# Straight-line rounds in two stages, key and query parts copied directly into the stack, and GpSimd's parts in another order

### Which function is being tuned?

```python
h = top_k_half(x, x @ score_proj) * sigmoid(score)       # 750 -> 375 tokens
h = h + attn_rel(layernorm(h))                           # 4 heads, relative positions
h = h + top2_of_8_experts(layernorm(h))                  # gelu experts
h = h + slice_attention(layernorm(h))                    # 8 heads, 64 slices
h = h + query_expert_attention(layernorm(h))             # below, the last stage

# query_expert_attention, per sequence (s = 375 tokens), 4 heads of 16, 4 query experts each
sx = x @ hl_w + hl_b
q[n, e] = sx[n] @ wq[n, e].T ; k[n] = sx[n] @ wk[n].T ; v[n] = sx[n] @ wv[n].T
att = softmax(q @ k.T * sqrt(16) + causal)               # 16 query sets against 4 key sets
out = att @ v  -> gated mix of the 4 experts -> two norms and a small 2-layer net -> head gate
```

### What was edited?

- `unrolled` is new. It calls `step(t, t % period)` for all rounds with constant arguments. It replaces `rounds` in all five engines of the first stage and in all five of the last one. `experts` and `slices` keep their loops. Nothing else changes in the first stage.
- The weights `w_heads` are laid out in another column order, so that the partitions of `parts` come out in the stack's order and one DMA can copy one part into its 16 rows. The DRAM tile `qk_dram` and its DMA go. The 12 copies now read `parts` in SBUF: the six that need only part 0 are issued when `hi_done` and the slot allow it, the other six after `parts_done`.
- ACT's `first_part` waits for `stacked` (all 12 copies of the previous sequence have landed) instead of `parts_stored`.
- POOL: `leave_rest(1, 2)` and `other_parts(1, 1)` move up to right behind `other_parts(1, 0)`, `other_parts(1, 2)` moves ahead of `take_norm_root(0)`, and before all of them POOL waits for `fx_ready` of `bs[5]` (`yield_port`).

```diff
--- before.py
+++ after.py
@@ -209,14 +209,14 @@
     wide[D, :, DH2] = 1.0
     k.add("w_sx_wide", wide.reshape(96, 128))
     k.add("w_sxT", np.concatenate([l["hl_w"].reshape(D, D), l["hl_b"].reshape(D, 1)], 1))
-    heads = z(D, 4, HE, 2, DH2)
+    queries, keys, values = z(D, 2, DH2, HE, 2), z(D, 1, 2, DH2, HE), z(D, 1, HE, 2, DH2)
     for n in range(HE):
         rows = slice(n * DH2, (n + 1) * DH2)
         for e in range(EE):
-            heads[rows, e % 2, n, e // 2] = l["wq"][n, e].T
-        heads[rows, 2, n, 0] = l["wk"][n].T
-        heads[rows, 3, n, 0] = l["wv"][n].T
-    k.add("w_heads", heads.reshape(D, 4, 128))
+            queries[rows, e % 2, :, n, e // 2] = l["wq"][n, e].T
+        keys[rows, 0, 0, :, n] = l["wk"][n].T
+        values[rows, 0, n, 0] = l["wv"][n].T
+    k.add("w_heads", np.concatenate([v.reshape(D, -1, 128) for v in (queries, keys, values)], 1))
     gw = z(128, EE, HE * EE)
     for n in range(HE):
         for e in range(EE):
...
@@ -284,6 +284,11 @@
             assert tally.n == per
     tally.base, tally.n = entry + count * per, 0
     for t in range(n - tail, n + lags):
+        step(t, t % period)
+
+
+def unrolled(step, lags, n, period=2, first=0):
+    for t in range(first, n + lags):
         step(t, t % period)
 
 
...
@@ -529,7 +534,7 @@
                 flat = s_dram.rearrange("(b c) p -> b (c p)", c=CI)
                 return flat[bass.ds(b, 1), :].to_broadcast((TP, N_IN))
 
-            rounds(sp, step, 5, Tally(own_sp), nb)
+            unrolled(step, 5, nb)
 
         @block.tensor
         def _(pe):
...
@@ -2206,21 +2211,21 @@
             return min(value, most) if isinstance(value, int) else value
 
         def sync(sp):
-            rows_of = qk_dram.rearrange("(a d) p i s -> p d a i s", d=DH2)
-            keys_of = qk_dram.rearrange("(h a d) p i s -> a p i d h s", a=2, d=DH2)
-
             def stack(b, slot):
 
                 wait(sp, e_ready, (b - 2) * NU)
                 wait(sp, stacked, b * 32 * len(q_parts))
-                sp.wait_ge(parts_done, (b + 1) * NP)
-                sp.dma_start(qk_dram, parts[:]).then_inc(parts_stored, 16)
-                sp.wait_ge(parts_stored, (b + 1) * 16)
-                for g, (qp, kp) in enumerate(zip(q_parts, k_parts)):
-                    rows = slice(g * DH2, (g + 1) * DH2)
-                    sp.dma_start(Q[rows, slot].rearrange("d (a i) s -> d a i s", i=2), rows_of[qp, :, :, 0:2]
-                                 ).then_inc(stacked, 16)
-                    sp.dma_start(K[rows, slot], keys_of[0, kp, 2]).then_inc(stacked, 16)
+                sp.wait_ge(hi_done, (b + 1) * NP)
+                for first in (True, False):
+                    for g, (qp, kp) in enumerate(zip(q_parts, k_parts)):
+                        rows = slice(g * DH2, (g + 1) * DH2)
+                        if (qp == 0) == first:
+                            sp.dma_start(Q[rows, slot].rearrange("d q s -> d (q s)"), parts[:, qp, 0:2, :]).then_inc(stacked, 16)
+                        if (kp == 0) == first:
+                            sp.dma_start(K[rows, slot].rearrange("d h s -> d (h s)"),
+                                         parts[0:DH2 * HE, kp, 2, :]).then_inc(stacked, 16)
+                    if first:
+                        sp.wait_ge(parts_done, (b + 1) * NP)
 
             def store(b, slot):
                 sp.wait_ge(h_ready, (b + 1) * 16)
...
@@ -2550,7 +2555,7 @@
                     scores_for_exp(bs[3], s[3], 23)
 
             slices_on[0](pe, EarlyTensor(fold, turn_input, project, project_values, project_plain))
-            rounds(pe, step, LAGS, own_x[0], nb, 3, first=2)
+            unrolled(step, LAGS, nb, 3, first=2)
 
         def scalar(act):
             def keep_input(b, slot):
...
@@ -2562,7 +2567,7 @@
             def first_part(b, slot, i):
                 act.wait_ge(p_ready, b * NP + i + 1)
                 if i == 0:
-                    wait(act, parts_stored, b * 16)
+                    wait(act, stacked, b * 32 * len(q_parts))
                 nc.scalar.copy(parts[:, 0, i, :], bank[:, in_bank(b, i), 0:S]).then_inc(hi_done, 1)
 
             def whole(b, slot, i):
...
@@ -3033,6 +3038,9 @@
                 nc.gpsimd.tensor_tensor(rooted[:], root[:].rearrange("p (a o) -> p a o", o=1).to_broadcast((TP, NT * HE, DH2)),
                                         gamma[:, i], ALU.mult).then_inc(root_done, 1)
 
+            def yield_port(b):
+                pool.wait_ge(fx_ready, b + 1)
+
             def step(r, par):
                 on, bs = [alive(r - i, nb) for i in range(LAGS + 1)], [r - i for i in range(LAGS + 1)]
                 s = [(par - i) % 3 for i in range(LAGS + 1)]
...
@@ -3040,9 +3048,12 @@
                     mask_context(bs[4], s[4], 0)
                 if on[5]:
                     take_root(bs[5], s[5], 0)
+                    yield_port(bs[5])
                 if on[1]:
                     leave_rest(bs[1], s[1], 1)
                     other_parts(bs[1], s[1], 0)
+                    leave_rest(bs[1], s[1], 2)
+                    other_parts(bs[1], s[1], 1)
                 if on[4]:
                     mask_context(bs[4], s[4], 1)
                     mask_context(bs[4], s[4], 2)
...
@@ -3051,17 +3062,13 @@
                 if on[4]:
                     mask_context(bs[4], s[4], 3)
                 if on[1]:
-                    leave_rest(bs[1], s[1], 2)
-                    other_parts(bs[1], s[1], 1)
+                    other_parts(bs[1], s[1], 2)
                 if on[0]:
                     take_norm_root(bs[0], s[0])
-                if on[1]:
-                    other_parts(bs[1], s[1], 2)
-                if on[0]:
                     leave_rest(bs[0], s[0], 0)
 
             slices_on[3](pool, EarlyGpsimd(clear, take_norm_root, leave_rest, other_parts))
-            rounds(pool, step, LAGS, own, nb, 3, first=2)
+            unrolled(step, LAGS, nb, 3, first=2)
 
         with nc.Block() as block:
             block.sync(sync)
```

More of the change, by code:

```diff
@@ L778, in step @@
                     scores(bs[3], s[3], 1)
-            rounds(pe, step, 5, Tally(own_pe), nb)
+            unrolled(step, 5, nb)
         @block.scalar
@@ L910, in step @@
                     keep_tokens(bs[2], s[2])
-            rounds(act, step, 5, Tally(own_act), nb)
+            unrolled(step, 5, nb)
         @block.vector
@@ L1156, in step @@
                     take_scores(bs[0], s[0])
-            rounds(dve, step, 5, own, nb)
+            unrolled(step, 5, nb)
         @block.gpsimd
@@ L1215, in step @@
                     take_root(bs[2], s[2])
-            rounds(pool, step, 5, own, nb)
+            unrolled(step, 5, nb)
 class Norm:
@@ L2113, in slices, with query_experts @@
         return tensor, scalar, vector, gpsimd
-def query_experts(k, ctx, qk_dram, out):
+def query_experts(k, ctx, out):
     nc, nb, F, B, W, bank = k.nc, k.nb, k.F, k.B, k.W, k.bank
@@ L2178, in query_experts @@
         folded, set_up, p_ready, v_ready, nz_ready, nz_done, v_kept = map(sem, ("folded", "set_up", "p", "v", "nz", "nz_done", "v_kept"))
-        hi_done, full_done, parts_done, parts_stored, stacked = map(sem, ("hi", "full", "parts", "parts_stored", "stacked"))
+        hi_done, full_done, parts_done, stacked = map(sem, ("hi", "full", "parts", "stacked"))
         m_ready, m_read, neg_ready, neg_turned, maxT_kept = map(sem, ("m", "m_read", "neg", "neg_turned", "maxT"))
@@ L2236, in step @@
                     store(r - LAGS, (par - LAGS) % 3)
-            rounds(sp, step, LAGS, own_x[2], nb, 3)
+            unrolled(step, LAGS, nb, 3)
             sp.wait_ge(stored, nb * 16)
@@ L2719, in scalar @@
             slices_on[1](act, EarlyScalar(keep_input, first_part, whole, keep_values))
-            rounds(act, step, LAGS, own_x[1], nb, 3, first=2)
+            unrolled(step, LAGS, nb, 3, first=2)
         def vector(dve):
@@ L2981, in vector @@
             slices_on[2](dve, EarlyVector(keep_folded, copy_tables, start_norm, apply_norm, not_zero))
-            rounds(dve, step, LAGS, own, nb, 3, first=2)
+            unrolled(step, LAGS, nb, 3, first=2)
         def gpsimd(pool):
@@ L3080, in one, with tower @@
     return h[:, bass.ds(b, 1), :].rearrange("p o f -> p (o f)")
-def tower(nc, nb, x, fpack, bpack, wpack, packs, s_dram, qk_dram, out):
+def tower(nc, nb, x, fpack, bpack, wpack, packs, s_dram, out):
     with ExitStack() as ctx:
@@ L3093, in tower @@
         with nc.cleanup_on_exit(), ExitStack() as c:
-            query_experts(k, c, qk_dram, out)
+            query_experts(k, c, out)
 def kernel(**inputs):
@@ L3111 @@
     out = nc.dram_tensor("out", (nb, S, D), F32, kind="ExternalOutput").ap()
-    qk_dram = nc.dram_tensor("query_key_parts", (128, 3, 3, S), BF16).ap()
     s_dram = nc.dram_tensor("scores", (nb * CI, TP), F32).ap()
-    tower(nc, nb, *args, (f, b, w), s_dram, qk_dram, out)
+    tower(nc, nb, *args, (f, b, w), s_dram, out)
     r = run_bass_kernel_spmd(nc, [arrays], core_ids=[0])
```

### Where does the old version spend its time?

One profiled execution on the slowest core, in us unless ns is written; L12 is line 12 of the kernel. 1 busy time (PEld: TensorE's weight loads), 2 busy tenths in 40 slices (PEclk: granted clock), 3 DMA queues, 4 the chain that ended last, 5 costly groups with the idle time before them and its releaser, 6 DMA issues.

```text
span 3388.6 us, 81043 instructions
## 1 busy us (share of the span) xinstructions
PE 3081.6 (91%) x24964; PEld 2193.7 (65%) x24964; DVE 2615.6 (77%) x7699; ACT 1817.5 (54%) x4484; POOL 1301.8 (38%) x1368
## 2 busy tenths in 40 slices
PE   0699999999999899998999998999999999999995
PEld 0588888888888634444777776666666666666663
DVE  4788888888888578886888865788777777778773
ACT  0355555555555445554766643555555555555552
POOL 1443444434344144441000022445445444444432
PEclk9999999999999989997888867999889989989996
DMA  4100000000000000000000013443333333333420
GB/s 140 35 22 22 14 21 14 21 20 15 21 14 8 1 1 0 0 0 1 1 0 0 0 28 58 71 66 64 59 59 59 58 59 60 70 57 63 68 36 4
DMA packets 74280, 110.98 MB, mean 33 GB/s; under 512 B 20105, under 2 KB 65481, under 8 KB 73577
## 3 DMA queue, kind: packets, MB, share of 16 engines
q1 hardware_dynamic: 72936, 106.85, 16.9%
q10 hardware_dynamic: 1024, 0.39, 0.0%
HBM read 76.01 MB, written 30.82 MB: 32 GB/s over the span
## 4 chain that ended last, share of the span: by engine, by line
PE 25%; issue 9%; POOL 6%; DMA 6%; DVE 5%; SPq 2%; ACT 1%; POOLq 0%; DVEq 0%; ACTq 0%
DMA qe_K<-query_key_parts 4%; PE psum L2329 3%; PE psum L1660 3%; PE psum L2315 2%; PE psum L2343 2%; POOL qe_root L3032 2%; PE psum L2302 2%; DMA query_key_parts<-qe_parts 2%; PE psum L2366 2%; PE psum L1689 2%; PE psum L1677 1%; SPq L2221 1%; PE psum L1731 1%; SPq L2223 1%; POOL qe_parts L3014 1%
## 5 line engine op out<-in xcount | busy, mean ns | idle before, releaser
L2782 DVE TENSOR_REDUCE qe_top<-psum 125x1 f32<-125x375 f32 (+2 forms) x896 | 500.8, 596 | 238.1 <-PE psum L2302 235.7
L2589 ACT ACTIVATE qe_E<-psum 125x375 f32<-125x375 f32 (+1 forms) x896 | 459.0, 531 | 285.1 <-PE psum L2302 261.0
L2302 PE MATMUL psum<-bconst 125*125 125x125 bf16 (+2 forms) x1792 | 491.3, 274 | 0.0
L625 PE MATMUL psum<-Q,K 96*125 96x125 f32 (+3 forms) x2304 | 404.5, 311 | 0.5 <-ACT E L836 0.4
L2315 PE MATMUL psum<-qe_K,qe_Q 96*125 96x375 bf16 (+2 forms) x1536 | 332.0, 300 | 59.4 <-DMA qe_K<-query_key_parts 32.3
L625 PEld LDWEIGHTS psum<-Q,K 96*125 96x125 f32 (+1 forms) x2304 | 334.3, 189 | 24.5 <-issue 1.2
L2329 PE MATMUL psum<-qe_Q,qe_K 97*125 97x375 bf16 (+2 forms) x1536 | 336.8, 299 | 2.4 <-ACT qe_E L2589 2.0
L1175 POOL TENSOR_TENSOR Q<-rot 64x375 f32<-64x375 f32 (+1 forms) x256 | 305.7, 1213 | 73.4 <-DVE rot L976 61.4
L836 ACT ACTIVATE E<-psum 125x500 f32<-125x500 f32 x384 | 226.2, 589 | 172.7 <-PE psum L645 169.5
L2315 PEld LDWEIGHTS psum<-qe_K,qe_Q 96*125 96x125 bf16 x1536 | 182.4, 148 | 167.1 <-DVE qe_top L2782 71.6
L2302 PEld LDWEIGHTS psum<-bconst 125*125 125x125 bf16 x1792 | 266.4, 149 | 9.8 <-issue 6.9
(11 more groups left out here) (341 smaller groups left out, 7199.7 us busy)
## 6 DMA issues: line engine op xcount, KB each, us to landing
qe_Q<-query_key_parts SPq DMA_DIRECT2D x192, 187.5 KB, 6.2
query_key_parts<-qe_parts SPq DMA_DIRECT2D x32, 843.8 KB, 3.6
s_row<-scores SPq DMA_DIRECT2D x32, 366.2 KB
qe_K<-query_key_parts SPq DMA_DIRECT2D x192, 46.9 KB, 6.6
x_tokens<-x SPq DMA_DIRECT2D x32, 187.5 KB
x_chunks<-x SPq DMA_DIRECT2D x4, 750.0 KB
E<-x SPq DMA_DIRECT2D x4, 750.0 KB
out<-qe_hout SPq DMA_DIRECT2D x32, 93.8 KB
```

Of the source, the lines that this page charges most:

```text
L625: nc.tensor.matmul(out[:, first * TP:(first + n) * TP].rearrange("p (o q) -> p o q", o=n), t.K[0:rows(h), par, h, jt * TP:(jt + 1) * TP], ...
L2302: return nc.tensor.matmul(out, B("ident_b")[0:TP, 0:TP], rhs, start=False, stop=True, skip_group_check=True)
L2589: nc.scalar.activation(E[:, e % 2, a:a + width], bank[0:TP, 4 + n % 2, 0:width], ACT.Exp).then_inc(e_done, 1)
L2782: nc.vector.tensor_reduce(dst, src, AX, ALU.max).then_inc(m_read, 1)
```

### How long did it take before?

| | before |
|---|---|
| time, median of 3 runs | 3391.55 us (3384.52 to 3399.00) |
| the profiled execution's own time | 3390.36 us |
| its span | 3388.6 us |
| PE busy | 3081.6 us, 91% |
| DVE busy | 2615.6 us, 77% |
| ACT busy | 1817.5 us, 54% |
| POOL busy | 1301.8 us, 38% |
| granted TensorE clock, mean | 0.92 |

### Faster or slower?

Faster: a run takes 5.6% less time than it did.

| | before | after |
|---|---|---|
| median, measured together (4 runs each) | 3395.28 us (3384.52 to 3429.60) | 3210.37 us (3198.64 to 3220.69) |
| ratio, 95% interval | | 0.9438 (0.9358 to 0.9518) |
| profiled execution, its span | 3390.36, 3388.6 us | 3219.86, 3218.1 us |

The change takes 5.6% off the time; the median is 5.4 us above the 3205 predicted.  After's four times lie at two levels, 3198.6 and 3200.9 or 3219.9 and 3220.7 us; the profiled execution is one of the upper level. The profile of before that is compared here is the one of the earlier trace rows. The median's nearness to the 3205 is partly luck: it is the middle of two levels, and none of the four times is closer than 4 us to it.

A forecast was written before the change was run, and what follows sets the result against it. PE was taken to bound the first stage, the parts' way through DRAM, with clock drops after stalls, the last. Savings 30 + 123 + 26 + 7 = 186 us off 3390.4 gave 3204, 3205 against the median; range 3180 to 3275.

The forecast's parts named there:

- first stage, 22 rounds: First stage written out: 22 rounds fall from 726.30 to 696.3 us at 31.65 each, saving 30 us (28 to 31).
- rounds 2 to 7: Last stage's early rounds, 222.6 us: less idle and slow-clock time, 26 us saved (18 to 32).
- rounds 8 to 31: Last stage's main rounds: from 967.7 us in all to 24 rounds of 35.2 us, 123 us saved.
- the rest: Last stage's remaining 164.8 us: 2.24 us before round 33 and a low-clock stretch behind it, 7 us saved.
- A full round: Last-stage round: 36.00 less 0.75 for `fx` and 0.62 for copies is 34.6, plus 0.6 allowance: 35.2 us.
- the tie on ACT and POOL's tighter round: Last stage: `first_part` at 2278.35 against copies landed 2276.8 to 2278.6, and POOL's reduced idle; 0.6 us a round allowed.
- The copies' pace and their landing: Last stage: 12 direct copies keep the DRAM pace, 14.5 us, landing 2276.8 to 2278.6; PE's wait at round start goes.
- one sign of being wrong: Last stage: an ACT idle before its `first_part` line that ends at a DMA would show the forecast wrong.
- The yield: Last stage: with POOL held back, DVE's two instructions take about 0.36 us each; 0.75 us of each round goes.
- The clock: Last stage: low-clock stretches go with the pauses, clock 1.00; some 5 us of a slow round is low clock.
- rival 2: Last stage: clock still falls once in two or three rounds, 8 to 12 times 5.8 us: 3250 to 3275; chance 0.13.
- Rival 1: Last stage: late copies hold ACT, PE's clock falls; 1.6 us late gives 42.6 us a round, 3415 total; chance 0.06.

The follow-up runs named there:

- the second (3198.37 us): Profile of a repeat of the changed kernel with nothing altered; that repeat's median 3197.8 us, ratio 0.9443 to the kernel before.
- first_stage_only: Kernel before with only the first stage's rounds written out; median 3364.9 us, ratio 0.9930 to the kernel before.
- last_stage_only: Kernel before with only the last stage's rounds written out, copies still through DRAM; median 3328.2 us, ratio 0.9827 to the kernel before.
- copies_late_7: Changed kernel with SP's second six copies held back, landing about 1.7 us later; median 3206.2 us, ratio 0.9431 to the kernel before.
- no_yield: Changed kernel without POOL's wait for `fx` ahead of the parts; median 3222.8 us, ratio 0.9522 to the kernel before.
- copies_with_loops: Changed kernel with the loops put back in the first and last stages; median 3290.0 us, ratio 0.9714 to the kernel before.
- slices_straight: Changed kernel with the slice stage's four loops written out too; median 3176.0 us, ratio 0.9384 to the kernel before.
- all_straight: Changed kernel with the experts' and slices' loops written out too, so no engine jumps; median 3181.8 us, ratio 0.9390 to the kernel before.
- after_again: The changed kernel run once more, nothing altered; median 3197.8 us, ratio 0.9443 to the kernel before.

### Why was the prediction right?

The sum was 186 us; the first profile shows 170.5 less time, the second (3198.37 us) 192.0. By the terms:

| term | predicted | first profile | second |
|---|---|---|---|
| first stage, 22 rounds | -30 | -30.0 | -30.0 |
| rounds 2 to 7 | -26 | -26.5 | -26.5 |
| rounds 8 to 31 | -123 | -128.4 | -128.4 |
| the rest | -7 | -6.5 | -8.4 |
| between the stages | 0 | +19.1 | +0.7 |

What is missing to the totals, 1.8 and 0.6 us, lies ahead of the 22 rounds of the first stage. The sum came out between the two profiles, and what parts them is the stretch between the stages, where the prediction put no change at all.

- *First stage.* Bound by PE, no new stall: 31.65 a round, as the written-out row had it, and DVE's issue waits of the earlier trace rows are gone. first_stage_only shows it alone.
- *Rounds 2 to 7.* The agreement is partly luck. The rows behind the 26 are the 4.62 us and two slow rounds at 5.8, together 16.2, and less than 1 us for each of the others; the 26 was taken, not added up. And these rounds are written out in before too: the same code took 222.6 us in before's profile, but 216.6 in first_stage_only's and 215.2 in last_stage_only's. Against those the gain is 19 to 21 us.
- *A full round.* 35.2 was predicted as 34.6 plus 0.6 for the tie on ACT and POOL's tighter round; it is 35.0, PE's 34.5 and 0.5 of small waits. The allowance was 0.2 too large, and the small waits that the list names are for `neg` and `fo`, not for ACT.
- *The copies' pace and their landing.* Parts ready were put at 2270.1, which is 14.0 us into round 8; they are ready at 14.4. The first copy starts 5.8 us into the round. The second half takes 8.4 us (2269.9 to 2278.3), where 7.3 plus 1 was put. The last copy lands 22.8 us into the round, where 20.7 to 22.5 was the forecast and `first_part` stood at 22.2. ACT waited 0.27 us in this round but 0.54 in the mean of the 24, with 1.4 at most; predicted were 0 to 0.3. So one sign of being wrong did come, an ACT idle at `first_part` that ends at a DMA. It cost PE nothing that its waits show, and copies_late_7 says why: 2.0 us of it can be borne. The pace of the DRAM copies held for an SBUF source: the second half's 0.72 MB in 8.4 us are 86 GB/s with its start, 97 without the 1 us put for it, against 99 in before. The Trainium skill (SBUF — State Buffer, "Door 1: The DMA port swizzle") has 104 GB/s as measured for partitions 0 to 15, and the trace agrees in size. That the ports set this pace is not shown; no run varies the number of partitions of a copy.
- *The yield.* 0.75 us a round predicted, 0.9 measured (21.7 us in 24 rounds); `fx` at 0.36 as put. The Trainium skill (SBUF — State Buffer, "Who interferes with whom") has a DVE instruction with two SBUF inputs contend with a GpSimd instruction that reads SBUF, and the trace agrees: 0.36 us alone, 1.04 and 1.02 in no_yield. POOL's masks beside DVE's additions, which that rule spoke against, did not show at PE: its waits for `fo` are 2.0 us in the 24 rounds.
- *The clock.* The largest part rested on the clock staying up once both pauses are gone. It does: 1.00 from round 8 to 31. last_stage_only and copies_with_loops show that with either kind of pause left some rounds stay at 39 to 42 us, 37.7 in the mean (rival 2's picture, with 0.95). Which of the direct copies and the new order removed the wait for K is open, as said above.
- *Rival 1* had the right mechanism and the wrong price. It put a landing 1.6 us late at 42.6 us a round; copies_late_7, 1.7 late, has 35.3. The step that failed in it is that ACT's wait was carried over to PE in full. Its 5.8 us for the clock (41.86 less 36.00) also holds 1.2 us of idle time that round 11 has over round 8, so that part was counted twice. There are at least 2.0 us of slack between ACT's `first_part` and PE's `project`. Between there and 3.6 us late the price becomes real: 39.2 us a round.
- *Not in the sum:* the 19 us between the stages. That the same code can differ by 20 us in its low-clock time was not foreseen; the range covered it. The forecast's own bounds add up a little narrower than stated: 34.6 a round and 32 us for rounds 2 to 7 give 3184, not 3180, and rounds of 36.3 give 3231, not 3235.

### What carries over to other kernels?

Where the clock falls behind short pauses, price a round as a whole, at the nearest row of full clock, not by the pauses: seven pauses of 3.2 us at jumps were worth 63 us. Look for every pause that lets it fall: with either of the two left, half of the 128 us was lost. Test the parts of such a change one by one; here the new order of POOL was never tried without the direct copies. When an order by hand hands a transfer's end to an engine that has other work queued, measure the slack behind that wait: here 1.7 us late cost 8 us and 3.6 us late cost 103 of the 128 us that rounds 8 to 31 had gained. A jump's cost can sit on another engine than the one that waits.

### What did the runs show of the hardware that was not expected?

- A DMA out of SBUF cost SP 0.60 us to issue, one from DRAM with the same destination 0.30 to 0.43; the shape of the source differs too, so which of the two makes the price is open. The second half's last issue lies 3.2 us behind its first.
- In the last stage pauses of 0.7 us (no_yield) left the clock at 2.4 GHz, while pauses of up to 1.2 us behind pauses of 0.7 (last_stage_only) did not. In the slices the mean clock stays low even where PE shows next to no wait: 0.89 and 0.87 from 1577 to 1950 us in slices_straight and all_straight, with PE busy for 99% of it, against 0.88 in after_again.
- The same code took 889 to 895 us or 914 us between the stages from one profile to another, and the difference is time at 1.2 GHz.
- 32 rounds of straight code on five engines brought no stall that counts: from 120 us on, after shows one issue wait of PE in the first and the last stage (0.6 us), and in its 22 first-stage rounds DVE has three, of 0.3 us at most, with one of 1.4 us ahead of them. It is not free of them: in the straight slices of slices_straight DVE has five, of up to 0.8 us.
